# Masks ahead of values in layer 1, layer 2's first masks made during layer 1's last stage, and residual sums behind the last low part

## The chip, the cores and the metric

One core of one Trainium2 chip runs the whole program. The metric is device time in microseconds: the median of several executions. Lower is better.

## The reference, cut to what matters

Sixteen graphs (x is 16 x 512 x 384, each with a 512 x 512 adjacency matrix of zeros and ones) go through two residual blocks. Block one holds layers 0 and 1, block two holds layers 2 and 3.

```python
# block one, layers 0 and 1 ("softmax" layers)
u = h @ h.T / sqrt(384);  a = softmax(u);  delta = a * adj
attn = delta / (sum(delta) + 1e-10)
ctx = (attn * upper) @ hl + diag(attn) * hs + (attn * lower) @ hr
h = relu(layernorm(ctx) * g + beta)
# block two, layers 2 and 3 ("bilinear" layers)
u = (h @ (h @ Wl.T).T on and above the diagonal, where adj is set;
     h @ (h @ Wr.T).T below it, where adj transposed is set) / sqrt(384)
attn = exp(u) * adj / (sum + 1e-10);  ctx = attn @ (h @ Wlin.T + b)
h = relu(layernorm(ctx) * a + b)
# each block: x = x + block(relu(layernorm(x)))
```

## The kernel before, in words

The kernel takes the graphs in eight pairs (graph 0 and graph 1 of a pair, called b = 0 and b = 1). One pair is one pass of about 309 us. Every product is made in three matmuls from a high and a low part (`split_product`, line 578): hi x hi, hi x lo, lo x hi. ScalarE copies a PSUM bank out as the high part, and VectorE subtracts it from the bank to give the low part. There are eight PSUM banks, handed out to the jobs in turn, and TensorE waits, before it writes into a bank, for the engine that emptied it last (`open_bank`).

The order of the work is a list of sections, the same for every engine (`sections`), and each engine has its own program that walks through the list and does its share: E (scores), F (values, exponentials and masks), H (the third product), D (transposes of the masked attention), T (transposes of the next layer's input), K (the contexts and their layer norm), L and R (the norm and the residual). The part that matters runs, for each pair: ... E(0,1) scores, F(1,1), H(1,1), D(1,1), T(0,2), K(1,1), E(0,2), F(0,2), H(0,2), T(1,2), K(0,2), where (b, l) is the graph and the layer.

What the engines do there:

- F(1,1): VectorE finds the row maxima (line 912), then, for each of eight value tiles, makes the low part (`value_lo`, line 884), and behind the first four it multiplies a row tile of `e` by the adjacency matrix (line 1017, the mask). A guest's work lies between: the residual sums of graph 0 (`residual`, line 960), whose gain and bias are applied on GpSimd (`affine`, lines 1215 and 1219). GpSimd also takes the upper triangle of the diagonal blocks (line 1260). After the eight tiles come the offset for the norm of x (line 935) and the diagonal parts (lines 922 and 925).
- H(1,1): VectorE adds a bias to the third product (line 1082) and so empties its four banks.
- D(1,1): TensorE transposes the masked attention (line 694) in five jobs. ScalarE makes the high parts (line 861) and VectorE the low parts (line 1094).
- T(0,2): TensorE transposes (line 637). ScalarE writes the high part and a full copy (lines 814 and 815), and GpSimd subtracts for the low part `hTlo` (line 1245).
- K(1,1): 60 matmuls; VectorE forms each context tile (lines 1113 to 1135). In the first pass the engines also split the next layer's weights there (ScalarE line 742, VectorE line 879, GpSimd line 1191).
- E(0,2): six products of 9 matmuls; VectorE makes their low parts (line 987). The guest is graph 1's residual of block one: VectorE multiplies by the gain (line 954), GpSimd adds the bias (line 1219), VectorE adds the residual (line 960). `SUM_AT` says behind which low part each of the four sums goes. On GpSimd, behind the guest's bias, come the masks of the bilinear layer: four 128 x 128 blocks of `adj` (line 1266), and twice four blocks of `upper` (lines 1275 and 1279). The bilinear scores of F(0,2) need them.
- F(0,2): VectorE masks the two kinds of scores as they come (lines 1049 to 1065), weighs them (line 888) and between them takes the statistics of graph 1's x. Its offset (line 935) lets ScalarE normalise graph 1's x (line 756), which T(1,2) transposes (line 637).

Of the kernel before, what the change touches and what calls it, by code (L numbers as in the profile page):

```python
# [28 lines left out]
ALU = mybir.AluOpType  # L29
# [10 lines left out]
PLAIN, MAXED = (0,), (1,)  # L40
# [35 lines left out]
GUEST = {("F", 0, 0): (1, LAYERS - 1), ("F", 1, 1): (0, 1), ("E", 0, 2): (1, 1), ("E", 1, LAYERS - 1): (0, LAYERS - 1)}  # L76

NORM_AT = 1
GAIN_AT, SUM_AT = (0, 1, 1, 2), (4, 5, 5, 5)


def ago(it, turns):

    it, earlier = it if isinstance(it, tuple) else (it, 0)
    return (it, earlier + int(turns))
# [26 lines left out]
def program(nc, x, x_t, adj, adj_t, wl, bl, ws, bs, wr, br, ln_w, ln_b, w_left, w_right, w_lin, b_lin, ln_a, ln_b2, norm_t, out):  # L112
    G, S, D = x.shape
    NT, NC, PAIRS = S // P, D // P, G // 2
# [70 lines left out]
    with ExitStack() as ctx:  # L185
# [12 lines left out]
        adjs = [sb(f"adj{b}", [P, NT, S]) for b in range(2)]  # L198
# [677 lines left out]
        def _(dve):  # L876
# [33 lines left out]
            def row_max(b, l, t, it):  # L910
                dve.wait_ge(full["U"].sem, full["U"].at(it, (b, l, t)))
                dve.tensor_reduce(vecs["rmax"][:, b, l, t:t + 1], source_of("U", b, l, t)[:, :], AX_X, ALU.max).then_inc(max_done.sem, 1)
                dve.wait_ge(max_done.sem, max_done.at(it, (b, l, t)))
                dve.tensor_scalar(vecs["nmax"][:, b, l, t:t + 1], vecs["rmax"][:, b, l, t:t + 1], -SCALE, None,
                                  ALU.mult).then_inc(nmax_done.sem, 1)
# [47 lines left out]
            def run(s, b, l, it, last):  # L963
# [32 lines left out]
                if s == "F" and soft:  # L996
                    if l in PLAIN:
                        dve.wait_ge(adjt_in[b].sem, adjt_in[b].at(ago(it, 1), "a"))
                    else:
                        dve.wait_ge(adj_in[b].sem, adj_in[b].at(ago(it, 1), "a"))  # L1000
                    for t in range(NT):
                        if guest and guest[:2] != (0, 1):
                            gain(guest[0], guest[1], t, guest[2])
                    for t in range(1, NT if l in MAXED else 1):
                        row_max(b, l, t, it)
                    for i in range(2 * NT):
                        value_lo(b, l, i, it)
                        if i == 0 and (b, l) == (0, 0):

                            for side in range(2):  # L1010
                                rows = slice(side * NT, (side + 1) * NT)
                                dve.memset(vhi[:, rows, D + side:D + side + 1].bitcast(F32), 1.0)
                                dve.memset(vhi[:, rows, D + 1 - side:D + 2 - side].bitcast(F32), 0.0)
                            dve.memset(vlo[:, :, D:DX].bitcast(F32), 0.0).then_inc(ones_done.sem, 1)
                        if i < NT:
                            dve.wait_ge(exp_done.sem, exp_done.at(it, (b, l, i)))
                            dve.tensor_tensor(e[:, i, :], e[:, i, :], (adjt if l in PLAIN else adjs)[b][:, i, :],  # L1017
                                              ALU.mult).then_inc(masked_done.sem, 1)
                        if guest and 1 <= i <= NT:
                            residual(guest[0], guest[1], i - 1, guest[2])  # L1020
                        if beside:
                            for tile in {NT: (0, 1), NT + 1: (2, 3)}.get(i, ()):
                                stats_x(beside[0], beside[1], tile, beside[2])
                            if i == NT + 1:
                                aggregate_x(*beside)
                        if l in PLAIN and 1 <= i <= NT:
                            diagonal_parts(b, l, i - 1, it)
                        if l in PLAIN and i > NT:
                            plain_att_lo(b, l, i - NT - 1, it)
                        if beside and i == 2 * NT - 1:  # L1030
                            offset_x(*beside)
                    if l in MAXED:
                        for t in range(NT):
                            diagonal_parts(b, l, t, it)
# [150 lines left out]
        def _(pool):  # L1185
# [35 lines left out]
            def diagonal(a):  # L1221

                v = a[:, :, :].rearrange("p t s -> p (t s)")
                return [v[:, t * (S + P):t * (S + P) + P] for t in range(NT)]

            def run(s, b, l, it, last):
                soft = l in SOFT
                beside = beside_of(s, b, l, it, last)
# [18 lines left out]
                if s == "F" and soft:  # L1247
                    for i in range(2 * NT):
                        if i == 2 * NT - 2 and beside:
                            root_x(*beside)  # L1250
                        if l in PLAIN and 1 <= i <= NT:

                            t, blk = i - 1, diagonal(e)[i - 1]
                            pool.wait_ge(diag_done.sem, diag_done.at(it, (b, l, t)))
                            pool.wait_ge(lower_done.sem, lower_done.at(it, (b, l, t)))
                            pool.tensor_tensor(blk, blk, m_lo[:, :], ALU.mult).then_inc(upper_done.sem, 1)
                        if l in MAXED and i < NT:

                            pool.wait_ge(masked_done.sem, masked_done.at(it, (b, l, i)))
                            pool.tensor_tensor(upper[:, i, :], diagonal(e)[i], m_up[:, :], ALU.mult).then_inc(upper_done.sem, 1)  # L1260
                if s == "E" and not soft:
                    if l == 2:

                        pool.wait_ge(masked_done.sem, masked_done.at(it, (b, 1, NT - 1)))
                        for blk in diagonal(adjs[b]):
                            ins = pool.tensor_tensor(blk, blk, m_up[:, :], ALU.mult)
                        ins.then_inc(adjr_done.sem, 1)
                        pool.wait_ge(adjt_in[b].sem, adjt_in[b].at(ago(it, 1), "a"))

                    pool.wait_ge(left_done.sem, left_done.at(it, (b, l, 0), 1))  # L1270
                    if l == 2 and b == 0:

                        pool.wait_ge(full["D"].sem, full["D"].at(it, (1, 1, NT)))
                    for t, blk in enumerate(diagonal(adjt[b])):
                        ins = pool.tensor_tensor(upper[:, t, :], blk, m_up[:, :], ALU.mult)
                    ins.then_inc(adjl_done.sem, 1)
                    pool.wait_ge(adjl_done.sem, adjl_done.at(it, (b, l, 0)))
                    for t, blk in enumerate(diagonal(adjt[b])):
                        ins = pool.tensor_tensor(upper[:, t, :], blk, upper[:, t, :], ALU.subtract)
                    ins.then_inc(adjl2_done.sem, 1)  # L1280
                    if b == 0 and none_left(l, last):
                        normalise_xt(it)
                if s == "F" and not soft:
# [80 lines left out]
```

## Time and profile before

| | us |
|---|---|
| median of 3 runs (lowest to highest) | 2523.58 (2522.39 to 2524.62) |
| the profiled execution, own time | 2525.17 |
| its span | 2523.5 |
| TensorE busy (matmul) | 2474.0 |
| VectorE busy | 1798.2 |
| GpSimd busy | 1117.1 |
| ScalarE busy | 1064.2 |

The own time of the profiled execution lies 1.7 us above its span. A busy time is what an engine spends in instructions; waits are not in it. TensorE's granted clock was 0.995 of its full speed over the span. In a timeline row, the bracket at the end tells how long the engine sat idle before the row and which instruction released it. The page's "L" numbers are lines of the kernel. PE is TensorE, DVE is VectorE, ACT is ScalarE, POOL is GpSimd.

### The profile page before, as it was taken

How to read it: one execution, taken by the hardware profiler on the slowest of the kernel's cores; microseconds unless marked ns; L12 is line 12 of the kernel's file. 1: busy time of each engine (PE TensorE's matmuls, PEld its weight loads, DVE VectorE, ACT ScalarE, POOL GpSimd, SP SyncE). 2: the span in 40 equal slices, each digit the busy share in tenths (PEclk: the TensorE clock that was granted, in tenths of full speed). 3: DMA queues.
4: the chain of work that ended last, by engine and by line, in shares of the span. 5: the costliest groups of instructions: out<-in, count | busy, mean ns of one | idle time of the engine just before them, and what ended most of it. 6: DMA issues, size and time to landing. Idle time of an engine off the chain costs nothing. (4 is left out here: it accounts for less than half of the span.)

```text
span 2523.5 us, 39238 instructions
## 1 busy us (share of the span) xinstructions
PE 2474.0 (98%) x14328; PEld 2358.7 (93%) x14328; DVE 1798.2 (71%) x4671; ACT 1064.2 (42%) x2037; POOL 1117.1 (44%) x1207
## 2 busy tenths in 40 slices
PE   7999999999999999999999999999999999999997
PEld 7998899999999999999999999999999999999897
DVE  5686587865868667786687856878568785787756
ACT  4544434444343444434433444444344343444443
POOL 2136741366314563245721556225553255533544
PEclk9999999999999999999999999999999999999999
DMA  6202241222411223122231223302233022331110
GB/s 220 95 17 104 100 166 66 73 64 73 148 67 73 88 78 120 66 91 81 96 108 48 92 81 121 103 29 91 81 129 112 11 91 81 133 109 44 33 60 26
DMA packets 92559, 218.87 MB, mean 87 GB/s; under 512 B 10960, under 2 KB 44240, under 8 KB 92368
## 3 DMA queue, kind: packets, MB, share of 16 engines
q1 hardware_dynamic: 92368, 216.36, 25.1%
q8 instruction: 115, 1.88, 0.3%
q14 instruction: 76, 0.62, 0.1%
HBM read 189.54 MB, written 26.80 MB: 86 GB/s over the span
## 5 line engine op out<-in xcount | busy, mean ns | idle before, releaser
L578 PE MATMUL bank<-whi,hThi 128*128 128x384 f32 x1536 | 519.1, 338 | 1.9 <-DVE vlo L884 0.8
L578 PE MATMUL bank<-whi,hTlo 128*128 128x384 f32 x1536 | 516.2, 336 | 0.0
L578 PE MATMUL bank<-wlo,hThi 128*128 128x384 f32 x1536 | 516.0, 336 | 0.0
L1245 POOL TENSOR_TENSOR hTlo<-hTf,hThi 128x512 fp32r<-128x512 f32 x147 | 191.6, 1308 | 248.7 <-ACT hTf L815 245.0
L578 PEld LDWEIGHTS bank<-whi,hThi 128*128 128x128 f32 x1536 | 288.9, 188 | 4.3 <-issue 2.2
L578 PEld LDWEIGHTS bank<-wlo,hThi 128*128 128x128 f32 x1536 | 289.0, 188 | 1.2
L578 PEld LDWEIGHTS bank<-whi,hTlo 128*128 128x128 f32 x1536 | 288.7, 188 | 0.0
L819 ACT ACTIVATE vhi<-bank 128x512 fp32r<-128x512 f32 x192 | 113.0, 594 | 357.2 <-PE bank L578 357.2
L578 PE MATMUL bank<-vhi,hThi 128*128 128x256 f32 (+1 forms) x768 | 239.7, 312 | 3.9 <-issue 3.8
L578 PE MATMUL bank<-vhi,hTlo 128*128 128x256 f32 (+1 forms) x768 | 237.3, 309 | 0.0
L578 PE MATMUL bank<-vlo,hThi 128*128 128x256 f32 (+1 forms) x768 | 237.1, 309 | 0.0
L578 PE MATMUL bank<-hTlo,whi 128*128 128x512 f32 x576 | 227.4, 395 | 0.0
L578 PE MATMUL bank<-hThi,whi 128*128 128x512 f32 x576 | 226.6, 393 | 0.0
L578 PE MATMUL bank<-hThi,wlo 128*128 128x512 f32 x576 | 224.8, 390 | 0.0
L578 PE MATMUL bank<-vhi,attThi 128*128 128x386 f32 x640 | 221.9, 347 | 2.8 <-DVE attTlo L930 1.1
L578 PE MATMUL bank<-vlo,attThi 128*128 128x386 f32 x640 | 216.5, 338 | 0.0
L578 PE MATMUL bank<-vhi,attTlo 128*128 128x386 f32 x640 | 216.1, 338 | 0.0
L884 DVE TENSOR_TENSOR vlo<-bank,vhi 128x384 fp32r<-128x384 f32 x256 | 138.7, 548 | 95.7 <-ACT vhi L747 95.7
L850 ACT ACTIVATE e<-e 128x512 f32<-128x512 f32 x128 | 80.7, 632 | 295.3 <-POOL e L1289 295.3
L762 ACT ACTIVATE n<-n,off,rs 128x384 f32<-128x384 f32 x256 | 160.3, 698 | 106.2 <-DVE off L1163 106.2
L987 DVE TENSOR_TENSOR vlo<-bank,vhi 128x512 fp32r<-128x512 f32 x192 | 130.7, 685 | 101.9 <-ACT vhi L819 100.4
L1219 POOL TENSOR_TENSOR hs<-hs,gb 128x384 f32<-128x384 f32 x128 | 157.8, 1250 | 84.8 <-DVE hs L954 82.2
(144 smaller groups left out, 6121.6 us busy)
## 6 DMA issues: line engine op xcount, KB each, us to landing
whi<-w_kept SPq DMA_DIRECT2D x84, 576.0 KB, 3.9
wlo<-w_kept SPq DMA_DIRECT2D x84, 576.0 KB, 4.9
adjT<-in_adj_t_dram SPq DMA_DIRECT2D x16, 1024.0 KB, 7.9
adj<-in_adj_dram SPq DMA_DIRECT2D x16, 1024.0 KB, 9.9
xin<-in_x_dram SPq DMA_DIRECT2D x32, 384.0 KB, 3.4
out_dram<-x SPq DMA_DIRECT2D x32, 384.0 KB, 2.9
wraw<-in_x_t_dram SPq DMA_DIRECT2D x14, 768.0 KB, 9.7
wraw<-x_rows_kept SPq DMA_DIRECT2D x14, 512.0 KB, 4.3
```

Of the source, the lines that this page charges most:

```text
L578: ins = pe.matmul(dst, a, c, start=(k == 0), stop=(k == total - 1))
L762: act.activation(n[:, t, :], n[:, t, :], ACT.Identity, bias=vecs["off"][:, b, l, t:t + 1], scale=vecs["rs"][:, b, l, t:t + 1]).then_inc(no ...
L819: act.activation(mhi[:, i, :], source_of("M", b, l, i)[:, :], ACT.Copy).then_inc(mhi_done.sem, 1)
L850: act.activation(e[:, t, :], e[:, t, :], ACT.Exp, scale=SCALE).then_inc(exp_done.sem, 1)
L884: dve.tensor_tensor(dst, source_of("V", b, l, i)[:, 0:D], hi.bitcast(F32), ALU.subtract).then_inc(vlo_done.sem, 1)
L987: dve.tensor_tensor(mlo[:, i, :], source_of("M", b, l, i)[:, :], mhi[:, i, :].bitcast(F32), ALU.subtract).then_inc(mlo_done.sem, 1)
L1219: pool.tensor_tensor(hs[:, t, :], hs[:, t, :], gb[:, 1, :], ALU.add).then_inc(affine_done.sem, 1)
L1245: pool.tensor_tensor(htlo[b][:, c, :], htf[:, relu_done.index[(b, l, c)] % HRING, :], hthi[b][:, c, :].bitcast(F32), ALU.subtract).then_in ...
```

## The change

There are three edits.

1. In F(b,1), VectorE does the masks of row tiles 0 and 1 ahead of the first low part of the values, and the other two masks move up by two places.
2. The twelve mask operations on GpSimd for (0,2) are taken out of E(0,2) and put at D(1,1), behind a wait for graph 1's last bias addition (`hs_done` of tile 3) and ahead of the `hTlo` subtractions of T(0,2). The others stay where they were.
3. `SUM_AT` becomes (5, 5, 5, 5): in E(0,2) and E(1,3) the first residual sum goes behind the sixth low part, not the fifth.

```diff
-GAIN_AT, SUM_AT = (0, 1, 1, 2), (4, 5, 5, 5)
+GAIN_AT, SUM_AT = (0, 1, 1, 2), (5, 5, 5, 5)
...
+                    def mask(t):
+                        dve.wait_ge(exp_done.sem, exp_done.at(it, (b, l, t)))
+                        dve.tensor_tensor(e[:, t, :], e[:, t, :], (adjt if l in PLAIN else adjs)[b][:, t, :],
+                                          ALU.mult).then_inc(masked_done.sem, 1)
+                    lead = 2 if l in MAXED else 0
+                    for t in range(lead):
+                        mask(t)
                     for i in range(2 * NT):
                         value_lo(b, l, i, it)
...
-                        if i < NT:
-                            dve.wait_ge(exp_done.sem, exp_done.at(it, (b, l, i)))
-                            dve.tensor_tensor(e[:, i, :], e[:, i, :], (adjt if l in PLAIN else adjs)[b][:, i, :],
-                                              ALU.mult).then_inc(masked_done.sem, 1)
+                        if i + lead < NT:
+                            mask(i + lead)
...
+            def explicit_masks(b, l, it):
+                if l == 2:
+                    pool.wait_ge(masked_done.sem, masked_done.at(it, (b, 1, NT - 1)))
+                    for blk in diagonal(adjs[b]):
+                        ins = pool.tensor_tensor(blk, blk, m_up[:, :], ALU.mult)
+                    ins.then_inc(adjr_done.sem, 1)
+                    pool.wait_ge(adjt_in[b].sem, adjt_in[b].at(ago(it, 1), "a"))
+                pool.wait_ge(left_done.sem, left_done.at(it, (b, l, 0), 1))
+                if l == 2 and b == 0:
+                    pool.wait_ge(full["D"].sem, full["D"].at(it, (1, 1, NT)))
+                for t, blk in enumerate(diagonal(adjt[b])):
+                    ins = pool.tensor_tensor(upper[:, t, :], blk, m_up[:, :], ALU.mult)
+                ins.then_inc(adjl_done.sem, 1)
+                pool.wait_ge(adjl_done.sem, adjl_done.at(it, (b, l, 0)))
+                for t, blk in enumerate(diagonal(adjt[b])):
+                    ins = pool.tensor_tensor(upper[:, t, :], blk, upper[:, t, :], ALU.subtract)
+                ins.then_inc(adjl2_done.sem, 1)
...
+                if (s, b, l) == ("D", 1, 1):
+                    pool.wait_ge(hs_done.sem, hs_done.at(it, (1, 1, NT - 1)))
+                    explicit_masks(0, 2, it)
                 if s == "E" and not soft:
...
+                    if (b, l) != (0, 2):
+                        explicit_masks(b, l, it)
```

## Rows read from the trace of the kernel before

**Rows 1.** The page, busy time by engine.
```profile
PE 2474.0 (98%) x14328; PEld 2358.7 (93%) x14328; DVE 1798.2 (71%) x4671; ACT 1064.2 (42%) x2037; POOL 1117.1 (44%) x1207
```

**Rows 2.** The waits of TensorE, whole program: us in total, times, longest us.
```profile
PE bank L694 <- DVE hs L1082: 4.7, 8, 0.8
...
PE bank L578 <- issue: 3.8, 1, 3.8
...
PE bank L637 <- ACT n L756: 2.4, 7, 0.4
...
PE bank L578 <- DVE vlo L884: 1.3, 2, 0.8
```

**Rows 3.** Timeline of TensorE, third pass: start us, us, instruction.
```profile
791.23 0.63 PE L694 MATMUL bank<-ident,lower 128*128 128x128 f32 x4 [0.55 <-DVE hs L1082]
...
793.36 0.42 PE L578 MATMUL bank<-vhi,attThi 128*128 128x386 f32 x1
...
804.24 0.40 PE L578 MATMUL bank<-hThi,whi 128*128 128x512 f32 x1
...
834.31 1.53 PE L637 MATMUL bank<-ident,n 128*128 128x128 f32 x12 [0.39 <-ACT n L756]
...
836.03 0.34 PE L578 MATMUL bank<-linhi,attTlo 128*128 128x386 f32 x1
836.41 0.42 PE L578 MATMUL bank<-linhi,attThi 128*128 128x386 f32 x1
...
837.30 0.42 PE L578 MATMUL bank<-linhi,attThi 128*128 128x386 f32 x1
```

**Rows 4.** Timeline of VectorE, third pass, F(1,1) to F(0,2).
```profile
775.79 0.56 DVE L884 TENSOR_TENSOR vlo<-bank,vhi 128x384 fp32r<-128x384 f32 x1 [1.91 <-ACT vhi L747]
...
777.34 1.04 DVE L1017 TENSOR_TENSOR e<-e,adj 128x512 f32<-128x512 f32 x1
...
784.46 1.00 DVE L898 BATCH_NORM_STATS2 xstats<-x 128x6 f32<-128x384 f32 x2
...
790.54 1.94 DVE L1082 TENSOR_TENSOR hs<-bank,bias 128x384 f32<-128x384 f32 x4
...
797.58 1.63 DVE L1121 SCALAR_TENSOR_TENSOR n<-bias,sums,n 128x384 f32<-128x384 f32 x1
...
816.71 1.15 DVE L960 SCALAR_TENSOR_TENSOR x<-hs,xin 128x384 f32<-128x384 f32 x1
817.78 0.68 DVE L987 TENSOR_TENSOR vlo<-bank,vhi 128x512 fp32r<-128x512 f32 x1
...
823.96 0.29 DVE L1049 TENSOR_TENSOR e<-bank,adj 128x128 f32<-128x128 f32 x1 [3.00 <-issue]
...
830.27 0.42 DVE L935 SCALAR_TENSOR_TENSOR xoff<-xmv,xroot 128x4 f32<-128x4 f32 x1
```

**Rows 5.** Timeline of GpSimd, third pass, the same stretch.
```profile
776.33 1.50 POOL L1219 TENSOR_TENSOR hs<-hs,gb 128x384 f32<-128x384 f32 x1
...
794.90 3.90 POOL L1245 TENSOR_TENSOR hTlo<-hTf,hThi 128x512 fp32r<-128x512 f32 x3 [6.28 <-ACT hTf L815]
...
817.39 2.68 POOL L1266 TENSOR_TENSOR adj<-adj,m_up 128x128 f32<-128x128 f32 x4
...
822.15 1.72 POOL L1279 TENSOR_TENSOR upper<-adjT,upper 128x128 f32<-128x128 f32 x4
```

**Rows 6.** VectorE's low parts of values, all: duration ns min/median/max, first and last start.
```profile
L884 DVE TENSOR_TENSOR vlo<-bank,vhi x256: 531/545/559, 28.7 to 2335.5; 128x384 fp32r<-128x384 f32 x128
```

**Rows 7.** Timeline of VectorE in F(1,2), third pass.
```profile
859.64 0.56 DVE L884 TENSOR_TENSOR linlo<-bank,linhi 128x384 fp32r<-128x384 f32 x1 [0.77 <-ACT linhi L747]
...
868.60 0.42 DVE L935 SCALAR_TENSOR_TENSOR xoff<-xmv,xroot 128x4 f32<-128x4 f32 x1
```

**Rows 8.** Timeline of ScalarE, first pass, K(1,1): the weight splits.
```profile
168.51 3.28 ACT L742 ACTIVATE whi<-wraw 128x1152 fp32r<-128x1152 f32 x3
```

**Rows 9.** Busy time by engine in one stretch of the first pass; then granted clock, DMA.
```profile
194.00:199.00 5.00, 4.90 (x18) 4.93 (x19) 3.12 (x5) 0.00 (x0) 4.92 (x10) 0.50 0.42 109
```

More of the change, by code:

```diff
@@ L1260, in run @@
                             pool.tensor_tensor(upper[:, i, :], diagonal(e)[i], m_up[:, :], ALU.mult).then_inc(upper_done.sem, 1)
+                if (s, b, l) == ("D", 1, 1):
+                    pool.wait_ge(hs_done.sem, hs_done.at(it, (1, 1, NT - 1)))
+                    explicit_masks(0, 2, it)
                 if s == "E" and not soft:
[L1262 to L1280, printed above, removed]
+                    if (b, l) != (0, 2):
+                        explicit_masks(b, l, it)
                     if b == 0 and none_left(l, last):
```

## The prediction

> **What bounds the kernel.** I read the busy times first: TensorE is busy 2474.0 of 2523.5 us [rows 1]. So only its 49.5 idle us can be won, and moving work on another engine counts only where TensorE waits for it, or would. The view of waits says which of those idle times lie near the edits [rows 2]: 4.7 us in eight waits for VectorE's bias addition (line 1082) ahead of the last job of D(1,1); 2.4 us in seven waits for ScalarE's normalised x ahead of T(1,2); 1.3 us for a low part of values, twice, the longer one in the first pass in F(0,1); one of 3.8 us in the first pass, ahead of the first scores of F(0,2). Then I took one whole pass, the third, in TensorE's timeline and compared starts with the spacing of undisturbed matmuls, since short waits don't appear in the list: the 60 matmuls of K(1,1) from 793.36 to 804.24 are 0.18 apart, a transpose takes about 0.11 (1.53 for twelve with the last one's length) [rows 3]. That shows more:
>
> - at D(1,1), 0.55 of idle time, and then 16 transposes (1.76) that take 2.13 until K starts at 793.36, so 0.37 more: about 0.9 together [rows 3]
> - at T(1,2), 0.39 with some 0.15 of restart, and in K(0,2) behind it two late starts: 836.03 to 836.41 is 0.38 for one matmul where 0.18 is usual, 836.41 to 837.30 is 0.89 for three and not 0.54 [rows 3]: 0.55 + 0.20 + 0.35, less some restart, about 1.0 together.
>
> So some 1.9 us a pass can be won, 15 us over eight passes, and not more.
>
> **Edit 1, the masks ahead of values.** In F(1,1) VectorE idles 1.91 us until the first low part at 775.79, and from there works without a pause to the statistics at 784.46 [rows 4]. The statistics, the offset, the diagonal parts and the bias additions (790.54, 1.94 for four) follow in one chain, and TensorE waits for the first of these additions [rows 3, 4]. Two masks put into the 1.91 us ought to shorten the chain by two masks. A mask that runs alone advances VectorE by 0.60 (the estimate: 0.56 for a low part of 384 columns, which advances by 0.47, scaled to 512 columns); one that meets a GpSimd operation took 1.04, and the guest's bias addition before it took 1.50 [rows 4, 5]. The low parts never do that: 531 to 559 ns over all 128 [rows 6]. So an operation of VectorE with both inputs in SBUF and one of GpSimd take turns, and one that reads a PSUM bank does not. The guest's eight GpSimd operations, of which that at 776.33 is the sixth, take about 1.0 each (the estimate: 1.50 less the half us for which it waited for the mask begun at 776.3), so they fill VectorE's idle time too. I let the two engines take turns, with 0.47 for a mask that has waited, 0.34 for such a residual sum (estimates: 0.60 and 0.47 less the start that the wait covers), 0.47 for a low part: mask 0 ends at 774.6, mask 1 waits for the fourth of them and ends at 776.1, which is later than the first low part could start; masks 2 and 3 and the first residual sum each wait as well (777.6, 779.05, 780.4). The statistics then start at 783.6 to 784.3 and not at 784.46. So of the 1.2 to 1.6 us promised, 0.2 to 0.9 arrive; I take 0.5, the middle, and the bounds are 0 and the whole 0.9 that TensorE loses there. The Trainium skill, SBUF — State Buffer, section "Who interferes with whom", has the same rule: a VectorE instruction with two SBUF inputs contends with a GpSimd instruction that reads SBUF, and the second to issue blocks until the first is through; the trace agrees (1.04 against 0.68). Without that rule edit 1 would bring the whole 0.9 a pass and the sum would be 3 us lower.
>
> In F(0,1) there is no guest, and TensorE doesn't wait for VectorE except in the first pass: 0.82 us for a low part behind four masks [rows 2]. Two masks earlier by some 1.2 us remove it: 0.9 with the restart. This wait is followed by undisturbed work up to D(1,1).
>
> **Edit 2, twelve GpSimd operations moved.** Before, they run from 817.39 to 823.87, and VectorE, which needs them for the first bilinear score, waits 3.00 us for them [rows 4, 5]. With that wait gone its chain runs with the matmuls. How much earlier the offset comes: before, from the end of the wait's predecessor (820.96) to 830.27 is 9.31; in F(1,2), where VectorE isn't held, from 860.20 to 868.60 is 8.40 [rows 4, 7]. So at least 0.9 earlier, and up to 3.0, the whole wait. ScalarE's normalised x was late by 0.39, so that wait goes. The late starts of K(0,2) are the low parts of the values and of the attention that queue on ScalarE behind the same normalisation; they gain the same 0.9 to 3.0, less the 0.55 that TensorE is itself earlier. I take all 1.0 (lower bound 0.7). This holds in seven passes; the first shows no such wait.
>
> The cost lies at the new place. GpSimd waits for the last bias addition (790.54 + 1.94 = 792.48), 12 operations follow, and behind them stands `hTlo`, idle-waiting for 6.28 us before, from 794.90 to 798.80 [rows 4, 5]. At 0.43 each (1.72 for four, uncontended [rows 5]) the twelve take 5.3 with their waits: with the 0.5 of edit 1 they end at 797.3, and `hTlo` ends at 801.2 to 802.1. E(0,2) starts at 804.24, or 803.3 to 803.7 after [rows 3]. Slack 1.2 to 2.5: free. At 0.67 each (2.68 for four beside the residual sums [rows 5]) it would be 8.0, and `hTlo` would be 1 to 2 us late.
>
> Next, VectorE in K(1,1): before, one of its additions hit `hTlo` and took 1.63, not 0.62 [rows 4]. Now `hTlo` falls between 797.3 and 802, on three or four of them, so the norm of K(1,1) ends 0 to 1.0 later. Behind it queue the norm on ScalarE, gains, bias and the low parts of E(0,2). There VectorE is through with the fifth low part when the first sum starts at 816.71, and starts the sixth at 817.78 [rows 4]; edit 3 takes that sum from between them, so about 1.0 of slack and no loss.
>
> The first pass differs. There ScalarE splits the next weights (168.51, three) behind its `hTf` copies, whose last waits for `hTlo` 0 [rows 8], and VectorE splits behind it before it starts K(1,1). All that chain moves with `hTlo`, which came 2.4 us behind the bias additions (792.48 to 794.90 [rows 4, 5]) and now comes 5.3 behind them: 2.9 us, or 2.4 with what edit 1 gives. It ends in the 3.75 us wait at the first scores [rows 2]. So the first pass loses 2.5, by an estimate that takes the third pass's rows for the first. Behind that wait the granted clock was 0.50 for 5 us, 1.2 GHz and not 2.4 [rows 9]; a longer wait may lengthen that: 0 to 2 us, I take 1.0.
>
> **Edit 3, the sums.** In E(0,2) the first sum no longer delays the sixth low part (816.71 + 1.15 reaches past 817.78 [rows 4]): 0.1 a pass. In E(1,3) it takes the sum out of an idle stretch of VectorE and puts it behind the last low part, about 0.6 later, where VectorE waits for TensorE in any case: nothing.
>
> **The sum.** Seven passes of 0.5 + 1.0 + 0.1 = 1.6: 11.2. First pass: +0.9 - 2.5 - 1.0 = -2.6. Together 8.6 faster. Against the span 2523.5 that is 2514.9, and the profiled execution's own time 2525.17 becomes 2516.6; against the median of 2523.58 it is 2515.0, which I forecast.
>
> **The rivals.**
>
> - *Edit 1 brings nothing in the passes with a guest* (turn-taking eats it all): 7 x 1.1 - 2.6 = 5.1, 2518.5. For it: mask 1 ends after the time at which the first low part started. Against it: low parts fit into GpSimd's turns. With an edit 2 that keeps only its bound (0.7) it is 2520.6. Chance 0.2.
> - *Edit 1 brings all 0.9* and the first pass loses only 2.5: 7 x 2.0 + 0.9 - 2.5 = 12.4, 2511.2. Chance 0.12.
> - *The new place is the new wait (slower).* If the twelve operations and `hTlo` take turns with VectorE's K(1,1) so often that each costs 0.67, `hTlo` ends at 805.2 and E(0,2) waits 1.5 us a pass, and the norm of K(1,1) comes 2 us later, which puts the sixth low part 1.0 late. 8 x 2.5 + 2.6 + 1.5 - 7 x 1.6 = +13, so 2536; it turns the sign from about 1.6 us a pass, that is from an `hTlo` 3.3 us later than I expect. For it: the rows of 0.67. Against it: VectorE's low parts of D(1,1) read PSUM and stay out of the turns, which covers most of the twelve. Chance 0.08.
>
> **How the numbers follow.** My forecast has 0.60, with a range of its own from 2512 to 2518. Range for 8 in 10: 2509.5, below the second rival, to 2520.5, up to the first rival with the bound of edit 2. About 0.2% (5 us) is what a measurement tells from no change, so faster means under 2518.5: 0.60 + 0.12 and a little of the first rival, 0.73; within: 0.18; slower: 0.09.
>
> **What would show it.** Right: the wait of line 694 for line 1082 falls from 0.55 to under 0.2 a pass; VectorE's masks 0 to 2 show about 1 us each in F(1,1) of a late pass; the wait of line 637 for line 756 is gone; line 1049 waits for TensorE and not for `upper`; `hTlo` of T(0,2) starts 2 to 4 us after its copies; the wait at the first scores of F(0,2) in the first pass grows to about 6 us. Wrong: a wait of TensorE at the first matmul of E(0,2), or at the first scores of F(0,2) in every pass.

## The result and the profile after

| | before | changed |
|---|---|---|
| median of 5 runs each (lowest to highest), us | 2523.58 (2522.24 to 2524.93) | 2509.78 (2507.92 to 2512.2) |
| ratio, with 95% interval | | 0.9944 (0.9933 to 0.9955) |
| the profiled execution, own time / span, us | 2525.17 / 2523.5 | 2512.2 / 2510.5 |

The change makes the kernel 13.8 us faster, 0.56%. The forecast was 8.6 us, a time of 2515.0. The sign was right and the size wrong: the time lies at the lower end of the range, 2509.5 (the median just above it, 0.9944 x 2523.58 = 2509.4 just under it), and under 2511.2, the time of the rival in which edit 1 brings everything. The profiled execution of the changed kernel is one of its slower ones, so in its trace the gain is 13.0 us (2523.5 - 2510.5).

In the changed kernel lines from 1006 on have moved: the mask is L1008, the bias addition L1089 (1082 before), the gain and the bias on GpSimd L1222 and L1226 (1215, 1219), the low part of the attention L1101 (1094), the sums of K L1128 and L1131 (1121, 1124), `hTlo` L1273 (1245), the masks on GpSimd L1238, L1247, L1251 (1266, 1275, 1279), the weight split L1198 (1191).

Busy times of the page after, to be held against [rows 1]:

```profile
PE 2469.8 (98%) x14328; PEld 2363.4 (94%) x14328; DVE 1802.5 (72%) x4671; ACT 1064.0 (42%) x2037; POOL 1106.8 (44%) x1207
```

GpSimd is 10 us less busy: the twelve masks took 6.5 us a pass before (817.39 to 823.87) and take 5.2 now. TensorE's idle time went from 49.5 to 40.7 us, 8.8 of the 13.0. The other 4.2 are less busy time (2474.0 and 2469.8): a start that comes late by 0.1 or 0.2 us, or inside a row of several matmuls, is booked as busy and not as idle.

The waits of TensorE after, whole program (us in total, times, longest), to be held against [rows 2]:

```profile
PE bank L578 <- POOL wlo L1198: 3.0, 1, 3.0
PE bank L578 <- issue: 2.3, 1, 2.3
```

Both waits that the change was to remove are off the list: 4.7 us of L694 for the bias addition and 2.4 us of L637 for ScalarE's `n`. So is the low part in F(0,1), 0.8 us. A wait for GpSimd's part of the weight split has grown from 0.3 us to 3.0; it stands once, in the first pass.

Next, TensorE's timeline in the third pass after (start us, us, instruction, idle time before it in brackets), against [rows 3]:

```profile
791.17 0.63 PE L694 MATMUL bank<-ident,lower 128*128 128x128 f32 x4
...
793.30 0.41 PE L578 MATMUL bank<-vhi,attThi 128*128 128x386 f32 x1
...
804.17 0.40 PE L578 MATMUL bank<-hThi,whi 128*128 128x512 f32 x1
...
833.64 1.47 PE L637 MATMUL bank<-ident,n 128*128 128x128 f32 x12
834.87 0.42 PE L578 MATMUL bank<-linhi,attThi 128*128 128x386 f32 x1
...
836.73 0.34 PE L578 MATMUL bank<-linlo,attThi 128*128 128x386 f32 x1
```

The last job of D(1,1), at 791.17, waits for nothing. K(1,1) still starts late: 16 transposes of 0.11 are 1.76, and from 791.17 to 793.30 it is 2.13, so the 0.37 of before is all there. E(0,2) starts on time. T(1,2) waits for nothing, and from K(0,2)'s start to its 11th matmul it is 1.86 us. Before, the same stretch was 2.66:

```profile
835.59 0.42 PE L578 MATMUL bank<-linhi,attThi 128*128 128x386 f32 x1
...
838.25 0.34 PE L578 MATMUL bank<-linlo,attThi 128*128 128x386 f32 x1
```

That is the row that the forecast had read too short: it counted 0.55 of late starts up to 837.30 and stopped there, where 0.80 was lost by 838.25. K(1,1) had been read as evenly spaced, too, and is not quite: after this change its first 2.6 us still have three starts that come some 0.08 us late.

A yardstick for all that follows is the length of a pass, from the last job of D(1,1) (`bank<-ident,lower`, L694) to that of the next pass. The third pass was 309.49 before (791.23 to 1100.72) and is 307.39 after (791.17 to 1098.56). The last six lengths were 309.1 to 309.5 before (309.28 in the middle), with one of 310.42, and are 307.13 to 307.39 after. So the change brings 2.1 us a pass, where 1.6 was forecast and 1.9 was given as the most that could be won.

VectorE in F(1,1) and behind it, third pass after, against [rows 4]:

```profile
774.34 2.35 DVE L1008 TENSOR_TENSOR e<-e,adj 128x512 f32<-128x512 f32 x2
776.62 0.54 DVE L884 TENSOR_TENSOR vlo<-bank,vhi 128x384 fp32r<-128x384 f32 x1
777.08 1.05 DVE L1008 TENSOR_TENSOR e<-e,adj 128x512 f32<-128x512 f32 x1
...
778.52 1.04 DVE L1008 TENSOR_TENSOR e<-e,adj 128x512 f32<-128x512 f32 x1
779.49 1.38 DVE L960 SCALAR_TENSOR_TENSOR x<-hs,xin 128x384 f32<-128x384 f32 x1
...
784.41 1.00 DVE L898 BATCH_NORM_STATS2 xstats<-x 128x6 f32<-128x384 f32 x2
...
798.17 1.54 DVE L1131 SCALAR_TENSOR_TENSOR n<-bias,sums,n 128x384 f32<-128x384 f32 x1
...
801.18 1.35 DVE L1128 SCALAR_TENSOR_TENSOR n<-bias,sums,n 128x384 f32<-128x384 f32 x1
...
817.60 0.69 DVE L987 TENSOR_TENSOR vlo<-bank,vhi 128x512 fp32r<-128x512 f32 x1 [0.24 <-ACT vhi L819]
818.20 1.95 DVE L960 SCALAR_TENSOR_TENSOR x<-hs,xin 128x384 f32<-128x384 f32 x4
...
820.54 0.28 DVE L1056 TENSOR_TENSOR e<-bank,adj 128x128 f32<-128x128 f32 x1
```

And GpSimd in the same pass, against [rows 5]:

```profile
776.11 1.48 POOL L1222 TENSOR_TENSOR hs<-n,gb 128x384 f32<-128x384 f32 x1
777.66 1.35 POOL L1226 TENSOR_TENSOR hs<-hs,gb 128x384 f32<-128x384 f32 x1
...
792.50 1.71 POOL L1238 TENSOR_TENSOR adj<-adj,m_up 128x128 f32<-128x128 f32 x4 [3.93 <-DVE hs L1089]
...
795.96 1.72 POOL L1251 TENSOR_TENSOR upper<-adjT,upper 128x128 f32<-128x128 f32 x4
797.64 4.47 POOL L1273 TENSOR_TENSOR hTlo<-hTf,hThi 128x512 fp32r<-128x512 f32 x3
```

All four masks take turns with GpSimd. Each mask ends some 0.55 us behind the end of a GpSimd operation (776.14 and 776.69, 777.59 and 778.13, 779.01 and 779.56), as if it had waited for that end and then run, and both engines show more than they need alone. The twelve moved operations take 0.43 each and `hTlo` ends at 802.11, 2.1 us ahead of E(0,2). It meets two of VectorE's sums in K(1,1), 1.54 and 1.35 where 0.62 is usual; before it met one. At 820.54 VectorE starts its first bilinear score without the 3.00 us wait of before [rows 4].

### The profile page after: what moved, and what is told of

The parts are those of the page before. It is cut to its first block and busy times, and to the rows that moved or that the text cites. A ratio compares the mean times of both kernels' runs of the same rounds, so it can differ in the third digit from the quotient of the medians.

```text
span 2510.5 us, 39246 instructions
## 1 busy us (share of the span) xinstructions
PE 2469.8 (98%) x14328; PEld 2363.4 (94%) x14328; DVE 1802.5 (72%) x4671; ACT 1064.0 (42%) x2037; POOL 1106.8 (44%) x1207
## 5 line engine op out<-in xcount | busy, mean ns | idle before, releaser
L1273 POOL TENSOR_TENSOR hTlo<-hTf,hThi 128x512 fp32r<-128x512 f32 x147 | 195.8, 1339 | 214.9 <-ACT hTf L815 211.5
L1226 POOL TENSOR_TENSOR hs<-hs,gb 128x384 f32<-128x384 f32 x128 | 157.6, 1249 | 85.7 <-DVE hs L954 83.2
```

Of the source, the lines that this page charges most:

```text
L1226: pool.tensor_tensor(hs[:, t, :], hs[:, t, :], gb[:, 1, :], ALU.add).then_inc(affine_done.sem, 1)
L1273: pool.tensor_tensor(htlo[b][:, c, :], htf[:, relu_done.index[(b, l, c)] % HRING, :], hthi[b][:, c, :].bitcast(F32), ALU.subtract).then_in ...
```

## The experiments

Each kernel was timed in alternation with the kernel before on the same chip; the ratio is to that. Length of a pass is the yardstick above. The first four belong together (before: 2524.62, 20 runs).

**e1, edit 1 alone.**

```diff
-GAIN_AT, SUM_AT = (0, 1, 1, 2), (5, 5, 5, 5)
+GAIN_AT, SUM_AT = (0, 1, 1, 2), (4, 5, 5, 5)
...
-                if (s, b, l) == ("D", 1, 1):
-                    pool.wait_ge(hs_done.sem, hs_done.at(it, (1, 1, NT - 1)))
-                    explicit_masks(0, 2, it)
...
-                    if (b, l) != (0, 2):
-                        explicit_masks(b, l, it)
+                    explicit_masks(b, l, it)
```

> Only edit 1 (layer 1's first two masks ahead of the values). My theory: GpSimd's guest operations take turns with the masks, so VectorE's chain in F(1,1) gains about 0.6 us relative to TensorE and no more: the wait ahead of the last job of D(1,1) falls from 0.57 to near 0 in each of the eight passes, K(1,1) still starts 0.35 late, and the first pass saves another 0.9 in F(0,1). Sum 8 x 0.6 + 0.9 = 5.7, so 2517.9. Rival: two whole masks (1.2 us) arrive, then K(1,1)'s late start goes as well and the sum is 8 x 0.9 + 0.9 = 8.1, so 2515.5. Second rival: edit 1 is worth nothing by itself because the time comes back at T(1,2), whose wait for ScalarE (0.39) is fixed by VectorE's chain: then about 2522.

Measured: 2518.31, ratio 0.9975 (0.9966 to 0.9985), a pass of 308.50 to 308.82. TensorE's waits in e1:

```profile
PE bank L637 <- ACT n L756: 2.3, 7, 0.4
```

The wait at the last job of D(1,1) is gone, the one at T(1,2) stands as before. Edit 1 brings 0.64 us a pass (309.28 to 308.64) and not the 0.9 of which K(1,1)'s late start is a part: that late start is in e1 as well, 0.35. Both rivals about edit 1 (nothing, or all 0.9) fall.

**e2, edit 2 alone.**

```diff
-GAIN_AT, SUM_AT = (0, 1, 1, 2), (5, 5, 5, 5)
+GAIN_AT, SUM_AT = (0, 1, 1, 2), (4, 5, 5, 5)
...
-                    lead = 2 if l in MAXED else 0
+                    lead = 0
```

> Only edit 2 (the twelve GpSimd operations at D(1,1)). With SUM_AT as before, the first residual sum stands ahead of the sixth low part, and VectorE's K(1,1) ends 0.6 us later. Theory: the wait at T(1,2) and the late starts in K(0,2) go (1.3 us a pass in seven passes, 9.1), but the sixth low part comes 0.3 to 0.6 later and TensorE waits that long at the first scores of F(0,2) (7 x 0.4 = 2.8); the first pass costs 3. Sum 9.1 - 2.8 - 3 = 3.3, so 2520.3. Rival: the sixth low part isn't late, then 9.1 - 3 = 6, so 2517.5.

Measured: 2520.67, ratio 0.9986 (0.9977 to 0.9994), a pass of 308.49 to 308.80.

```profile
PE bank L578 <- issue: 7.1, 8, 2.6
PE bank L694 <- DVE hs L1089: 4.7, 8, 0.8
```

T(1,2) waits no more, but there is now a wait at the first scores of F(0,2) in every pass, where before only the first had one.

**e3, edits 1 and 2 without 3**, to see whether edit 3 is worth the 0.1 a pass that the forecast gave it.

```diff
-GAIN_AT, SUM_AT = (0, 1, 1, 2), (5, 5, 5, 5)
+GAIN_AT, SUM_AT = (0, 1, 1, 2), (4, 5, 5, 5)
```

> The changed kernel with SUM_AT (4,5,5,5) as before, that is edits 1 and 2 without 3. Theory: after edit 2 the fifth low part of E(0,2) ends only 0.25 us before the sixth can start, so a sum of 0.5 to 1.1 us between them makes TensorE wait 0.5 us a pass at the first scores of F(0,2): 8 x 0.5 = 4 above the changed kernel, so 2513.8. Rival: edit 3 is worth only the 0.1 us a pass of the kernel before: 2510.6.

Measured: 2516.39, ratio 0.9968 (0.9956 to 0.998), a pass of 307.88 to 308.06. VectorE and then TensorE in e3, third pass:

```profile
816.44 1.15 DVE L960 SCALAR_TENSOR_TENSOR x<-hs,xin 128x384 f32<-128x384 f32 x1
817.52 0.68 DVE L987 TENSOR_TENSOR vlo<-bank,vhi 128x512 fp32r<-128x512 f32 x1
```

```profile
817.30 0.34 PE L578 MATMUL bank<-whi,hTlo 128*128 128x384 f32 x1
818.30 0.36 PE L578 MATMUL bank<-vhi,hThi 128*128 128x256 f32 x1 [0.66 <-issue]
```

The residual sum stands between the fifth low part and the sixth, and the scores that need the sixth start 0.83 late (1.00 from 817.30 to 818.30, where 0.17 is usual). Without edit 3, edit 2 pays back 0.7 us a pass. The waits list books this under "issue"; the late low part is found only by laying VectorE's timeline beside it.

**e4, edits 2 and 3 without 1.**

```diff
-                    lead = 2 if l in MAXED else 0
+                    lead = 0
```

> The changed kernel without edit 1 (edits 2 and 3). Theory: the wait ahead of the last job of D(1,1) is back with 0.57 and 0.9 in the first pass's F(0,1): 8 x 0.6 + 0.9 = 5.7 above the changed kernel, 2515.5. Rival: edit 1 fills a gap whose time edits 2 and 3 win in any case, so within 2 us of the changed kernel: 2511.5.

Measured: 2516.66, ratio 0.9968 (0.9956 to 0.9981), a pass of 307.75 to 308.00, with the wait at L694 back (4.6 us, eight times). Against 309.28, edits 2 and 3 bring 1.5 us a pass. With e1's 0.64 that makes 2.1: edit 1 and the pair of 2 and 3 add up, because they free two different waits.

The next four shared their runs of before (2526.5, 9 runs).

**a1, the changed kernel once more**, as the neighbour of the next three; no edit.

> The changed kernel as it is, beside the variants below on one chip: 0.9944 of the kernel before, about 2510.5, with 307.2 us a pass from the second pass on.

Measured: 2512.24, ratio 0.9943 (0.9931 to 0.9955). Passes of 307.1 to 307.3, but two of 308.25. In these two, TensorE waited 0.45 us for a low part of the values and 0.57 for one of the attention in layer 3, about 194 to 197 us behind D(1,1). The same pair stands in one pass of before (310.42) and in none of the first profile of the changed kernel. So 1.1 us of the 13.0 between those two traces is chance.

**e5, first pass as before, the others changed.**

```diff
-                if (s, b, l) == ("D", 1, 1):
+                if (s, b, l) == ("D", 1, 1) and not in_first(it):
...
-                    if (b, l) != (0, 2):
+                    if (b, l) != (0, 2) or in_first(it):
```

> The changed kernel, but in the first pass the twelve GpSimd operations stay in E(0,2), as before. Theory: in the first pass hTlo holds up ScalarE's weight split behind it and with it VectorE's K(1,1), so edit 2 costs 2.5 to 3.5 there and this kernel is that much faster than the changed one, 2507.5; passes two to eight are the same, 307.2. Rival: the first pass is bound by GpSimd's own weight split (wlo, 3.0 us of wait in the changed kernel), which comes as late in any case: within 1 us of the changed kernel.

Measured: 2509.37, ratio 0.9935 (0.9922 to 0.9947). The 3.0 us wait for `wlo` is back at the 0.3 of before. The interval overlaps with that of a1, so the 2.5 us that edit 2 was to cost in the first pass are not shown by the times. The trace of the changed kernel shows the delay itself. TensorE's timeline after, first pass, where the first values and the first scores of F(0,2) start:

```profile
190.50 0.69 PE L578 MATMUL bank<-whi,hThi 128*128 128x384 f32 x1 [3.01 <-POOL wlo L1198]
...
196.08 0.55 PE L578 MATMUL bank<-vhi,hThi 128*128 128x256 f32 x1 [2.33 <-issue]
```

and the same two places in the kernel before:

```profile
188.51 0.45 PE L578 MATMUL bank<-whi,hThi 128*128 128x384 f32 x1 [0.27 <-POOL wlo L1191]
...
194.10 0.55 PE L578 MATMUL bank<-vhi,hThi 128*128 128x256 f32 x1 [3.75 <-issue]
```

Both come 2.0 us later, and D(1,1) came 0.76 earlier (161.73 against 162.49): 2.75 lost. All traces agree on this delay: from D(1,1) to these scores it is 31.6 us before and in e1, e5 and e9, which have the twelve operations in their old place there, 34.3 in the changed kernel and in a1, e2, e3, e4 and e10, and 32.1 in e6. What follows depends on the clock. Two stretches of the first pass (us from the start, busy times, granted clock, DMA share, GB/s), first in the changed kernel, then in a1, the same kernel in another execution:

```profile
193.00:196.00 3.00, 0.74 (x3) 0.23 (x1) 3.00 (x6) 0.49 (x1) 2.99 (x3) 0.50 0.00 0
196.00:199.00 3.00, 2.92 (x12) 2.95 (x13) 2.77 (x7) 0.00 (x0) 0.00 (x0) 0.50 0.29 81
```

```profile
193.00:196.00 3.00, 2.41 (x11) 2.44 (x12) 2.83 (x6) 0.00 (x0) 0.51 (x1) 0.51 0.13 36
196.00:199.00 3.00, 3.00 (x20) 3.00 (x19) 1.69 (x5) 0.07 (x1) 0.46 (x1) 0.92 0.86 243
```

The changed kernel's first trace has a granted clock of 0.50, 1.2 GHz, in both, and in the 3 us ahead of them (190 to 193) too; a1 has it in one of the three. From its D(1,1) to that of the second pass the one took 322.31 us, the other 318.87. In e2, e3, e4 and e10, which have edit 2 in the same form, it was 320.3 to 322.0, in before 319.39, in e5 319.71. The first pass varies by more than the disputed cost, and all of that lies behind the first scores: from there to the next D(1,1) it is 284.5 to 288.0 us in the six traces with the delay (284.54 in a1, 287.96 in the changed kernel) and 287.0 to 288.1 in the four without it.

**e6, the twelve operations behind `hTlo`** and not ahead of it.

```diff
-                if (s, b, l) == ("D", 1, 1):
-                    pool.wait_ge(hs_done.sem, hs_done.at(it, (1, 1, NT - 1)))
-                    explicit_masks(0, 2, it)
...
+                if (s, b, l) == ("T", 0, 2):
+                    explicit_masks(0, 2, it)
```

> The changed kernel with the twelve GpSimd operations behind the hTlo subtractions of T(0,2) and not ahead of them, still before E(0,2). Theory: hTlo comes early again, so the first pass gains about 2.5, but the twelve now take turns with five of VectorE's additions in K(1,1), 0.3 each, so the norm of K(1,1) comes 0.6 later and TensorE waits 0.35 a pass at the first scores of F(0,2): about 2510.5, even with the changed kernel, with 307.5 a pass. Rival: small operations don't hold VectorE up, the norm comes earlier than in the changed kernel, and it is the full 2.5 faster: 2508.

Measured: 2509.26, ratio 0.9934 (0.9921 to 0.9946), a pass of 307.17 to 307.39 and one of 308.23. My theory had a stall at the scores here, of 0.35 us, and there is none; the rival was right on that. VectorE's sums in K(1,1) met the operations in small portions:

```profile
791.80 1.63 DVE L1128 SCALAR_TENSOR_TENSOR n<-bias,sums,n 128x384 f32<-128x384 f32 x1
793.47 0.70 DVE L1131 SCALAR_TENSOR_TENSOR n<-bias,sums,n 128x384 f32<-128x384 f32 x1
...
795.64 0.93 DVE L1128 SCALAR_TENSOR_TENSOR n<-bias,sums,n 128x384 f32<-128x384 f32 x1
```

A sum beside GpSimd operations of 128 columns costs 0.1 to 0.3 more, one that meets `hTlo` costs 0.7 to 1.0 more. Seen over K(1,1) the two orders come to the same. In the first pass e6 is ahead (317.44 from D(1,1) to D(1,1), a wait of 0.8 for `wlo` and not 3.0, the scores 2.2 earlier), but its interval overlaps with the changed kernel's: a better version was not shown.

**e7, the guest's GpSimd work cut short.** The eight operations of gain and bias in F(1,1) work on 8 columns of 384; those of the other 376 are left out.

```diff
-                        pool.tensor_tensor(hs[:, t, :], n[:, t, :], gb[:, 0, :], ALU.mult).then_inc(gain01_done.sem, 1)
+                        pool.tensor_tensor(hs[:, t, 0:8], n[:, t, 0:8], gb[:, 0, 0:8], ALU.mult).then_inc(gain01_done.sem, 1)
...
-                    pool.tensor_tensor(hs[:, t, :], hs[:, t, :], gb[:, 1, :], ALU.add).then_inc(affine_done.sem, 1)
+                    w = 8 if (b, l) == (0, 1) else D
+                    pool.tensor_tensor(hs[:, t, 0:w], hs[:, t, 0:w], gb[:, 1, 0:w], ALU.add).then_inc(affine_done.sem, 1)
```

> The changed kernel with the guest's eight GpSimd operations in F(1,1) cut to 8 of 384 columns; it leaves out the gain and bias of most columns of layer 1's output for graph 0. Theory: these operations take turns with VectorE's masks and eat most of what edit 1 promises; without them VectorE's chain comes 1 to 2 us earlier, the rest of the wait at D(1,1) (0.1) and the late start of K(1,1) (0.35) vanish, so 306.7 a pass and 8 x 0.5 = 4 faster than the changed kernel: 2506.5. Rival: the late start of K(1,1) comes from ScalarE's high parts, which queue behind a normalisation, and stays: 307.1 a pass.

Measured: 2501.24, ratio 0.9907 (0.9892 to 0.9922), a pass of 306.4 to 306.5. VectorE in F(1,1), third pass:

```profile
767.12 1.28 DVE L1008 TENSOR_TENSOR e<-e,adj 128x512 f32<-128x512 f32 x2
769.13 0.56 DVE L884 TENSOR_TENSOR vlo<-bank,vhi 128x384 fp32r<-128x384 f32 x1 [0.73 <-ACT vhi L747]
769.61 0.68 DVE L1008 TENSOR_TENSOR e<-e,adj 128x512 f32<-128x512 f32 x1
```

The same two masks take 1.28 and not 2.35, the next 0.68 and not 1.05, and VectorE idles 0.73 us behind them where the changed kernel has none. The late start of K(1,1) is gone. This shows that what edit 1 didn't bring was held back by the guest on GpSimd: without it there are 0.75 us a pass more. With the starts of the third pass laid over those of the changed kernel, 0.12 of it is won ahead of the last job of D(1,1), 0.46 from there to K(1,1)'s start (1.67 us and not 2.13) and 0.2 at the late starts inside K(1,1). So 1.4 us a pass was lost in this stretch (0.64 and 0.75), and not the 0.9 that the forecast took for the whole.

The last four shared their runs of before (2526.94, 15 runs).

**e8, eight more operations behind the twelve**, to bring about the slower rival. They write to a buffer that nobody reads.

```diff
+        idle_blocks = sb("idle_blocks", [P, 8, P])
...
                     explicit_masks(0, 2, it)
+                    for k in range(8):
+                        pool.tensor_tensor(idle_blocks[:, k, :], m_up[:, :], m_lo[:, :], ALU.mult)
```

> The changed kernel with eight more GpSimd operations of the same size (their result is used by nothing) right behind the twelve, so hTlo of T(0,2) comes 3.5 us later. Theory: hTlo ends at 802.1 in the third pass and E(0,2) starts at 804.2, 2 us of slack, so TensorE waits 1.5 us at the first matmul of E(0,2) in each pass and about 3.5 more in the first: 7 x 1.5 + 3.5 = 14 above the changed kernel, about 2525, slower than or even with the kernel before. Rival: the products of E(0,2) wait less, because hTlo and VectorE's additions collide less where they now fall: under 5 above the changed kernel, 2516.

Measured: 2537.62, ratio 1.0045 (1.0031 to 1.0058): slower than before. GpSimd and then TensorE in e8, third pass:

```profile
803.56 4.72 POOL L1295 TENSOR_TENSOR idle_blocks<-m_up,m_lo 128x128 f32<-128x128 f32 x8
808.25 4.46 POOL L1274 TENSOR_TENSOR hTlo<-hTf,hThi 128x512 fp32r<-128x512 f32 x3
```

```profile
809.91 0.34 PE L579 MATMUL bank<-vhi,attTlo 128*128 128x386 f32 x1
812.81 0.47 PE L579 MATMUL bank<-hThi,whi 128*128 128x512 f32 x1 [2.57 <-issue]
```

`hTlo` ends at 812.71 and E(0,2) starts at 812.81, 2.7 us late. So the slack of the changed kernel's place is what the trace said, 2.1 us, and what goes beyond it stalls TensorE: counted from D(1,1), `hTlo` ended 4.7 us later than in the changed kernel, and 2.6 of it came through as the stall. The size was missed: 25 us more than the changed kernel (0.9944 x 2526.94 = 2512.8) and not about 14. The stall is 2.2 to 2.7 us in each of eight passes, some 20 us. The rest is the clock: in every second pass the matmuls behind the stall ran slowly. TensorE in e8, second pass:

```profile
501.68 0.77 PE L579 MATMUL bank<-hThi,whi 128*128 128x512 f32 x1 [2.57 <-issue]
502.25 0.63 PE L579 MATMUL bank<-hTlo,whi 128*128 128x512 f32 x1
502.67 0.63 PE L579 MATMUL bank<-hThi,wlo 128*128 128x512 f32 x1
```

They start 0.42 apart where 0.23 is usual, and go back to 0.23 at 504.68; the stretch from 502 to 505 has a granted clock of 0.58. Such a pass was 311.0 to 311.2 long, one without it 309.4 to 310.0. The stall itself was 2.2 or 2.6 us in both kinds.

**e9, edits 1 and 3 without 2.**

```diff
-                if (s, b, l) == ("D", 1, 1):
-                    pool.wait_ge(hs_done.sem, hs_done.at(it, (1, 1, NT - 1)))
-                    explicit_masks(0, 2, it)
...
-                    if (b, l) != (0, 2):
-                        explicit_masks(b, l, it)
+                    explicit_masks(b, l, it)
```

> The changed kernel without edit 2 (edits 1 and 3). Theory: edit 3 alone is worth only 0.1 us a pass, as long as the GpSimd masks stay in E(0,2), so 308.6 a pass and 2517.5, as edit 1 alone (0.9975). Rival: edit 3 is worth 0.75 a pass in any company, as it is with edit 2: 307.9 a pass, 2512.5.

Measured: 2521.7, ratio 0.9979 (0.997 to 0.9988), that of e1 (0.9975) within the intervals. The undisturbed passes are 308.7 to 308.9, as in e1; three others (309.5 to 309.7) have the pair of waits described at a1. Of the 0.2 us by which the first scores were late, 0.1 is gone, and the wait at T(1,2) has grown from 2.3 to 3.0 us: alone, edit 3 only moves idle time from one place to the next.

**e10, one mask ahead of values and not two.**

```diff
-                    lead = 2 if l in MAXED else 0
+                    lead = 1 if l in MAXED else 0
```

> The changed kernel with one mask ahead of the values and not two. Theory (turn-taking): the second mask waits for a GpSimd operation and ends later than the first low part could start, so most of the gain is the first mask's: VectorE's statistics in F(1,1) start 0.2 later, 307.4 a pass, 1.5 above the changed kernel. Rival: each mask is worth half: 307.5 to 307.6 a pass and half of the first pass's 0.9.

Measured: 2513.62, ratio 0.9949 (0.9935 to 0.9962), undisturbed passes of 307.33 to 307.51, so 0.15 longer than with two. A short wait for the bias addition is back (1.1 us in six, 0.3 the longest). VectorE in e10, third pass:

```profile
774.79 0.93 DVE L1008 TENSOR_TENSOR e<-e,adj 128x512 f32<-128x512 f32 x1
776.79 0.56 DVE L884 TENSOR_TENSOR vlo<-bank,vhi 128x384 fp32r<-128x384 f32 x1 [1.07 <-ACT vhi L747]
```

The first mask alone wins three quarters of edit 1: it fits wholly into the idle time ahead of the first low part. The second doesn't, as worked out.

**e11, e6 with the guest's gain in F(1,1) on VectorE**, ahead of the row maxima, so that GpSimd has only the four bias additions. The difference to e6 is this:

```diff
-                        if guest and guest[:2] != (0, 1):
+                        if guest:
...
-                    if (b, l) == (0, 1):
-                        pool.wait_ge(norm_done.sem, norm_done.at(it, (b, l, t)))
-                        pool.tensor_tensor(hs[:, t, :], n[:, t, :], gb[:, 0, :], ALU.mult).then_inc(gain01_done.sem, 1)
-                        pool.wait_ge(gain01_done.sem, gain01_done.at(it, (b, l, t)))
-                    else:
-                        pool.wait_ge(gain_done.sem, gain_done.at(it, (b, l, t)))
+                    pool.wait_ge(gain_done.sem, gain_done.at(it, (b, l, t)))
```

> The changed kernel with the twelve operations behind hTlo, as in the variant tried, and with the guest's four gain products in F(1,1) on VectorE ahead of the row maxima, where it waits for ScalarE, and not on GpSimd. Theory: GpSimd's part in F(1,1) halves and is over before the masks start, so masks and sums run unhindered, VectorE's chain comes 1 us earlier, and the late start of K(1,1) goes: 306.7 a pass, about 5 faster than the changed kernel, 2506. Rival: the row maxima come 2 us later, with them the exponentials and the values' high parts, and TensorE waits for a bank in F(1,1): 307.5 or more a pass.

Measured: 2510.12, ratio 0.9932 (0.992 to 0.9945), the same as e6. Undisturbed passes are 307.2 and K(1,1)'s late start of 0.35 is still there. VectorE in e11, third pass:

```profile
769.52 3.64 DVE L953 TENSOR_TENSOR hs<-n,gb 128x384 f32<-128x384 f32 x4
...
775.44 1.28 DVE L1007 TENSOR_TENSOR e<-e,adj 128x512 f32<-128x512 f32 x2
```

The first two masks are as short as in e7, but the four gains, which take turns with the bias additions at 0.91 each, put the masks off: the first starts 13.9 us ahead of the last job of D(1,1), where it is 16.8 in the changed kernel. The statistics start 7.0 ahead of it and not 6.8, so of some 3.5 us that the turns had cost (an estimate: four masks and four residual sums of the changed kernel, less their lengths alone) 0.2 are won. The contention was moved and not removed.

## Why the forecast was right in direction and short in size

- **Edit 1, a part of 0.9 a pass.** Right in mechanism: masks of about 1.0 and more by turns, the statistics 0.59 earlier (784.41; TensorE reached that F(1,1) 0.54 later than in the trace before, so this is 783.87 there, within 783.6 to 784.3), none of K(1,1)'s late start recovered. e7 shows the guest's work on GpSimd to be the cause: without it the first two masks take 1.28 and not 2.35. The size was 0.64 and not 0.5: the middle of 0.2 to 0.9 was a choice, so that it came near was in part luck, and the whole listed wait went, with its restart. By the Trainium skill, SBUF — State Buffer, section "Who interferes with whom", the second of two such operations is blocked until the first is through; the rows of 1.05 beside 0.68 in e7 agree.
- **Edit 2 with 3, 1.0 and 0.1 a pass.** This is the step that failed, and in size: the term for the late starts of K(0,2). e4 shows 1.5 for both edits. With the two third passes laid over each other by the count of matmuls, 0.05 to 0.1 is won at the first scores, 0.50 to 0.56 at T(1,2) (forecast: 0.55) and 0.80 to 0.85 in K(0,2). The forecast had 0.55 for the last, because it read the late starts up to 837.30 and not on to where they stop, and took 0.1 off the sum for restarts that the change removed too. The statement that no more than 1.9 us a pass can be won rests on the same reading.
- **Edit 3.** Worth 0.7 a pass beside edit 2 (e3) and nothing alone (e9). The working said that it takes the sum from ahead of the sixth low part; the 0.1 is what it adds to the kernel before, and as a price of edit 3 in this change it was wrong. The sum didn't suffer, as edit 2's gain was forecast without that loss.
- **The new place on GpSimd.** Right: 5.2 us for the twelve at 0.43 each, `hTlo` ending at 802.11 (801.2 to 802.1 forecast) with 2.1 us of slack, K(1,1)'s last statistics 0.6 later (0 to 1.0 forecast). e8 shows the slower rival: its mechanism is real, at 4.7 us more work on GpSimd.
- **The first pass, -2.6.** This is the second term that was mis-sized. F(0,1)'s wait went, as forecast, and brought 1.07 (0.9 forecast). The delay of the weight split is 2.75 counted from D(1,1) (2.9 forecast), and 2.1 once the 0.63 that edit 1 gives there is taken off (2.5 forecast). It showed elsewhere than forecast: it came as a wait of 3.0 for GpSimd's part ahead of the first values, and the one at the scores, which was to grow to about 6, stayed at 3.7 in a1 and is 2.3 in the changed kernel's trace, where the matmuls ahead of it ran at half clock. The 1.0 for a longer stretch at half clock is not shown: behind the first scores the first pass is no longer with the delay than without it (e5).
- **The sum.** By the rows of the two traces the start up to the first D(1,1) is 0.76 shorter (162.49, 161.73), the first pass from there 2.92 longer, the six up to the last D(1,1) 13.66 shorter (1856.95, 1843.29; 1.1 of it is the chance pass of 310.42), the tail 1.5 shorter: 13.0. The first length contains 0.6 of edit 1 in the second pass. So the seven passes gave 13.66 - 1.1 + 1.5 + 0.6 = 14.7, where 11.2 was forecast: 0.4 a pass from edit 2's term and 0.1 from edit 1's. The first pass gave 0.76 - 2.92 - 0.6 = -2.8 in this trace, near the -2.6 of the forecast, but by chance: the start of 0.76 is 1.07 in F(0,1) and 0.63 at D(1,1), less 0.95 that this execution lost in its first matmuls, from 17.11 to 21.9 us, whose starts were 0.43 apart for longer before they came down to 0.23. By the terms that repeat, the first pass is 1.07 + 0.63 - 2.75 = -1.05, and the whole is 13.6.
- **What stays open.** Two sets of runs give 0.9944 and 0.9943, 14 us, which is near the 13.6. Not settled is the clock in the first pass: a1's first pass was 3.4 us shorter than that of the changed kernel's trace, and five runs each of a1 and e5 couldn't tell whether edit 2 moves its middle.

## What to carry to other kernels

When short waits repeat in every pass, read TensorE's starts on past the last listed wait until the spacing is regular again, and count every late start, restarts too: they vanish together with the wait. A transfer of work to a free engine has a slack that can be read (here 2.1 us from the end of `hTlo` to the start that needs it); name also the instruction that comes up next on the engine that was relieved, since here a residual sum one place too early would have taken back 0.7 of 1.5 us. Where two engines take turns, moving an operation pays only as far as it lands outside the other's work.

## What the runs showed of the hardware

- A VectorE operation with both inputs in SBUF and a GpSimd operation stretch each other: a mask of 512 columns takes 0.64 a piece alone (1.28 for two in e7) and 0.93 to 1.05 beside GpSimd's gain and bias (2.35 for two in the changed kernel), which in turn take 1.35 to 1.48 and not 1.02. VectorE's low parts, which read PSUM, take 0.53 to 0.56 in either case. With GpSimd operations of 128 columns the loss of VectorE is small (0.70 or 0.93 for 0.62); one that meets `hTlo`'s 512 columns takes 1.35 to 1.63.
- A stall of 2.2 or 2.6 us on TensorE was followed in four passes of e8 by about 3 to 4 us of matmuls at half clock, 1.2 GHz, and in three by none (0.42 against 0.23 between starts). In the first pass one and the same kernel ran at that clock for some 9 us (changed) or 3 us (a1). So the price of a stall varied by some 1.4 us in e8, and that of the first pass by 3.4.
